# Column 0 of row blocks 2 to 15 multiplied during row block 1 in a two-layer graph kernel

### Which function is being tuned?

```python
x_drop = x * (u >= 0.1) / 0.9
x = layernorm(x + adj @ x_drop)                    # layer 1

norm = clip(norm_of_rows(x), 0, 10)                # layer 2
x_proj = tanh(norm) * x / (norm + 1e-8)
support = adj @ x_proj
n = clip(norm_of_rows(support), 0, 0.999)
out = (arctanh(n) * support / (n + 1e-8)) @ kernel + bias
return layernorm(x + out)
```

### What does the change do?

The 14 blocks of column 0 in rows 2 to 15 are taken out of their rows and become "early" steps in row 1: after the held block of column 0, three early blocks and three of row 1's remaining eleven steps take turns, and the last two early blocks stand behind the row's last held block. Each early block is summed by itself in one of two banks (`sums_both[0]` and `sums_part[3]`). VectorE turns its layer 1 half with eight transposes and adds it to `xres`; ScalarE copies its layer 2 half to `support`. In rows from 2 on, the layer 2 half of the row's sum is added to `support` by VectorE inside the turn, where ScalarE copied it before. The number of loads and of matmuls stays the same.

```diff
--- before.py
+++ after.py
@@ -41,6 +41,7 @@
 
 TURN_AFTER = 1
 COLUMN_AFTER = 5
+EARLY_RUN = 3
 FINISH_EVERY = 5
 GROUP = 2
 
@@ -88,8 +89,17 @@
         return steps
 
     for r in range(NB):
-        blocks = [("both", r, c) for c in range(r - 1)]
+        blocks = [("both", r, c) for c in range(r >= 2, r - 1)]
         blocks += [("first", r, c) for c in range(r + HELD[r], NB)]
+        if r == 1:
+            early = [("early", row, 0) for row in range(2, NB)]
+            order += blocks[:TURN_AFTER] + [("turn", 0)] + blocks[TURN_AFTER:COLUMN_AFTER] + column(0)
+            rest = blocks[COLUMN_AFTER:] + [("both", 1, 0)] + [("hold", 1, c) for c in range(HELD[1], 0, -1)]
+            while early:
+                order += early[:EARLY_RUN] + rest[:EARLY_RUN]
+                early, rest = early[EARLY_RUN:], rest[EARLY_RUN:]
+            order += rest
+            continue
         if r:
             order += blocks[:TURN_AFTER] + [("turn", r - 1)] + blocks[TURN_AFTER:COLUMN_AFTER]
             order += column(r - 1)
@@ -172,7 +182,7 @@
 
     def saved_through(r):
 
-        return 1 + 2 * r
+        return min(1 + 2 * r, 2 + r)
 
     with ExitStack() as es:
         def sb(name, shape):
@@ -216,6 +226,8 @@
         projected = [[bank[:].rearrange("p (t f) -> p t f", t=TB) for bank in pair]
                      for pair in (sums_both, sums_first)]
 
+        early_banks = [sums_both[0], sums_part[PARTS - 1]]
+
         block_loaded = [sem(f"block_loaded{i}") for i in range(SLOTS)]
         chunk_loaded = [sem(f"chunk_loaded{i}") for i in range(NT // CHUNK)]
         params_loaded = sem("params_loaded")
@@ -224,6 +236,9 @@
         row_summed = sem("row_summed")
         row_sums_saved = sem("row_sums_saved")
         row_joined = sem("row_joined")
+        early_saved = sem("early_saved")
+        early_turned = sem("early_turned")
+        support_begun = sem("support_begun")
         rows_projected = sem("rows_projected")
         projected_read = sem("projected_read")
         part_added = sem("part_added")
@@ -326,15 +341,19 @@
                                   xres[:, r * TB:(r + 1) * TB, :]).then_inc(out_stored, 16)
 
             k = 0
-            for step in order:
+            for i, step in enumerate(order):
                 r = step[1]
+                if step[0] == "early":
+
+                    act.wait_ge(block_released, uses[i][2])
+                    nc.scalar.copy(support[half(r), r // 2], early_banks[r % 2][F:P]).then_inc(early_saved, 1)
                 if step[0] == "hold" and step[2] == r:
 
                     act.wait_ge(row_summed, r + 1)
                     if r:
                         act.wait_ge(row_joined, r)
                     nc.scalar.copy(half_sum[:], sums_first[r % 2][F:P]).then_inc(row_sums_saved, 1)
-                    if r:
+                    if r == 1:
                         nc.scalar.copy(support[half(r), r // 2], sums_both[r % 2][F:P]).then_inc(row_sums_saved, 1)
                 if step[0] == "turn":
                     act.wait_ge(norm_ready, r + 1)
@@ -384,7 +403,7 @@
 
             def layer1_join(r):
 
-                dve.wait_ge(row_sums_saved, 1 if r == 0 else saved_through(r) - 1)
+                dve.wait_ge(row_sums_saved, r + 1 if r < 2 else saved_through(r))
                 if r:
                     done(V.tensor_tensor(row_sum[:], sums_both[r % 2][0:F], half_sum[:], ALU.add))
                     V.tensor_tensor(row_sum[:], sums_first[r % 2][0:F], row_sum[:], ALU.add).then_inc(row_joined, 1)
@@ -392,18 +411,33 @@
                     V.tensor_tensor(row_sum[:], sums_first[r % 2][0:F], half_sum[:], ALU.add).then_inc(row_joined, 1)
                 dve.wait_ge(row_joined, r + 1)
 
+            def turn(tiles):
+
+                for f in range(0, F, Q):
+                    for q in range(0, P, Q):
+                        last = V.transpose(turned[q:q + Q, :, f:f + Q], tiles[f:f + Q, :, q:q + Q])
+                return last
+
+            def early_end(i, r):
+                rows = slice(r * TB, (r + 1) * TB)
+                dve.wait_ge(block_released, uses[i][2])
+                turn(early_banks[r % 2][0:F].rearrange("p (t n) -> p t n", n=P)).then_inc(early_turned, 1)
+                dve.wait_ge(early_turned, r - 1)
+                done(V.tensor_tensor(xres[:, rows, :], turned[:], xres[:, rows, :], ALU.add))
+
             def layer1_end(r):
                 rows = slice(r * TB, (r + 1) * TB)
                 own = slice(0, TB)
-                for f in range(0, F, Q):
-                    for q in range(0, P, Q):
-                        last = V.transpose(turned[q:q + Q, :, f:f + Q], row_tiles[f:f + Q, :, q:q + Q])
-                done(last)
+                done(turn(row_tiles))
                 done(V.tensor_tensor(y[:, own, :], turned[:], xres[:, rows, :], ALU.add))
                 moments(y, TB)
                 done(V.tensor_scalar(base[:, 0, own], mv[:, own, 1], LN_EPS, None, ALU.add))
                 V.tensor_scalar(base[:, 1, own], mv[:, own, 1], float(F), None, ALU.mult).then_inc(root_asked, 1)
                 done(V.tensor_tensor(y[:, own, :], y[:, own, :], spread(mv[:, own, 0]), ALU.subtract))
+                if r >= 2:
+                    total = support[half(r), r // 2]
+                    V.tensor_tensor(total, sums_both[r % 2][F:P], total, ALU.add).then_inc(support_begun, 1)
+                    dve.wait_ge(support_begun, r - 1)
                 dve.wait_ge(root_ready, 2 + r + 1)
 
                 done(V.tensor_tensor(below[:, own], rooted[:, 0, own], rooted[:, 1, own], ALU.mult))
@@ -486,6 +520,8 @@
             k = 0
             touched = set()
             for i, step in enumerate(order):
+                if step[0] == "early":
+                    early_end(i, step[1])
                 if step[0] == "hold" and step[2] == step[1]:
                     layer1_join(step[1])
                 if step[0] == "turn":
@@ -523,16 +559,31 @@
                     c = step[2]
                     slot, nth, _ = uses[i]
                     pe.wait_ge(block_loaded[slot], 16 * nth)
+                if kind == "early":
+                    if r >= 4:
+                        pe.wait_ge(early_saved, r - 3)
+                        pe.wait_ge(early_turned, r - 3)
+                    pe.wait_ge(mapped, c + 1)
+                    for t in range(TB):
+                        last = nc.tensor.matmul(early_banks[r % 2][:], feats[:, t, :, :], ring[:, slot, t, :],
+                                                start=t == 0, stop=t == TB - 1)
+                    last.then_inc(block_released, 1)
                 if kind == "both":
-                    if c == 0 and r >= 2:
-
-                        pe.wait_ge(row_sums_saved, saved_through(r - 2))
+                    begin = c == (r >= 2)
+                    if begin and r == 2:
+                        pe.wait_ge(early_saved, NB - 2)
+                        pe.wait_ge(early_turned, NB - 2)
+                    if begin and r == 3:
+                        pe.wait_ge(row_sums_saved, saved_through(1))
+                    if begin and r >= 3:
                         pe.wait_ge(row_joined, r - 1)
+                    if begin and r >= 4:
+                        pe.wait_ge(support_begun, r - 3)
                     pe.wait_ge(mapped, c + 1)
                     for t in range(TB):
                         last = nc.tensor.matmul(sums_both[r % 2][:], feats[:, c * TB + t, :, :],
                                                 ring[:, slot, t, :],
-                                                start=c == 0 and t == 0, stop=c == r - 1 and t == TB - 1)
+                                                start=begin and t == 0, stop=c == r - 1 and t == TB - 1)
                     last.then_inc(block_released, 1)
                 if kind in ("first", "hold"):
                     start = c == (r + HELD[r] if r + HELD[r] < NB else NB - 1)
@@ -550,6 +601,9 @@
                     pe.wait_ge(mapped, c + 1)
                     if start and n >= PARTS:
                         pe.wait_ge(part_added, n - PARTS + 1)
+                    if start and n == PARTS - 1:
+                        pe.wait_ge(early_saved, NB - 2)
+                        pe.wait_ge(early_turned, NB - 2)
                     two_halves(sums_part[n % PARTS], 1, i, start, stop).then_inc(block_released, 1)
                 if kind == "finish":
                     rows = r
```

### What did one profiled run look like?

One profiled execution on the slowest core, in us unless ns is written; L12 is line 12 of the kernel. 1 busy time (PEld: TensorE's weight loads), 2 busy tenths in 40 slices (PEclk: granted clock), 3 DMA queues, 4 the chain that ended last, 5 costly groups with the idle time before them and its releaser, 6 DMA issues.

```text
span 973.2 us, 8646 instructions
## 1 busy us (share of the span) xinstructions
PE 921.1 (95%) x3264; PEld 344.0 (35%) x3264; DVE 318.5 (33%) x1030; ACT 52.5 (5%) x138; POOL 56.9 (6%) x49
## 2 busy tenths in 40 slices
PE   5678999999999999999999999999999999989993
PEld 1122333333333333333333343343433443434441
DVE  1130422315151514332341313303223033076775
ACT  0000000000000000000000000000000000002233
POOL 0000000000000000000000000000000000002332
PEclk9999999999999999999999999999999999999997
DMA  9999999999989999989599895997979989999970
GB/s 369 414 422 421 420 422 421 387 422 373 419 314 422 350 423 376 422 335 389 193 374 422 345 363 198 372 421 260 410 273 368 395 301 398 338 373 421 422 308 32
DMA packets 52599, 352.98 MB, mean 363 GB/s; under 512 B 6224, under 2 KB 8272, under 8 KB 10320
## 3 DMA queue, kind: packets, MB, share of 16 engines
q1 hardware_dynamic: 49824, 350.25, 90.2%
q10 hardware_dynamic: 2736, 2.20, 0.7%
HBM read 350.32 MB, written 2.10 MB: 362 GB/s over the span
## 4 chain that ended last, share of the span: by engine, by line
PE 81%; DMA 12%; SPq 3%; DVE 2%; ACT 1%; issue 1%; POOL 0%; ACTq 0%; POOLq 0%; DVEq 0%
PE sums_both L533 42%; PE sums_part L515 22%; PE sums_first L515 16%; DMA ring<-adj_dram 12%; SPq L269 2%; PE sums_both L563 1%; ACT xres L320 1%; PE sums_first L563 1%; SPq L264 1%; DVE stats L379 0%; POOL rooted L286 0%; DVE y L475 0%; DVE mv L382 0%; SPq L265 0%; DVE feats L475 0%
## 5 line engine op out<-in xcount | busy, mean ns | idle before, releaser
L533 PE MATMUL sums_both<-ring,feats 128*128 128x512 f32 x960 | 421.6, 596 | 2.8 <-DMA ring<-adj_dram 2.8
L515 PE MATMUL sums_first<-ring,feats 128*64 128x512 f32 x1088 | 251.5, 605 | 30.9 <-DMA ring<-adj_dram 30.8
L533 PEld LDWEIGHTS sums_both<-ring,feats 128*128 128x128 f32 x960 | 179.4, 190 | 244.8 <-issue 236.7
L515 PE MATMUL sums_part<-ring,feats 128*64 128x512 f32 x1088 | 240.4, 597 | 3.4 <-issue 3.4
L515 PEld LDWEIGHTS sums_first<-ring,feats 128*64 128x64 f32 x1088 | 73.3, 138 | 204.0 <-issue 139.6
L389 DVE TENSOR_TENSOR row_saved<-sums_both,row_saved 64x512 f32<-64x512 f32 x15 | 10.2, 683 | 390.4 <-ACT row_saved L336 390.4
L515 PEld LDWEIGHTS sums_part<-ring,feats 128*64 128x64 f32 x1088 | 77.7, 137 | 157.8 <-issue 156.8
L432 DVE TENSOR_TENSOR support<-sums_part,support 64x512 f32<-64x512 f32 x94 | 64.3, 684 | 141.3 <-PE sums_part L515 140.9
L296 POOL TENSOR_TENSOR rooted<-base,power 128x8 f32<-128x8 f32 x16 | 27.8, 1736 | 830.5 <-DVE base L405 830.5
L433 DVE TENSOR_TENSOR support<-sums_part,support 64x512 f32<-64x512 f32 x95 | 65.9, 694 | 3.3
L336 ACT COPY row_saved<-sums_first 64x512 f32<-64x512 f32 x16 | 9.3, 580 | 710.5 <-PE sums_first L515 710.5
(11 more groups left out here) (51 smaller groups left out, 152.9 us busy)
## 6 DMA issues: line engine op xcount, KB each, us to landing
ring<-adj_dram SPq DMA_DIRECT2D x330, 1024.0 KB, 10.2
xres<-x_dram SPq DMA_DIRECT2D x8, 256.0 KB, 15.9
support<-u_dram SPq DMA_DIRECT2D x8, 256.0 KB, 15.8
out_dram<-xres ACTq DMA_DIRECT2D x16, 128.0 KB, 6.0
selw<-selector_dram ACTq DMA_DIRECT2D x1, 32.0 KB, 3.3
selw<-weight_dram ACTq DMA_DIRECT2D x1, 32.0 KB, 3.8
bias_sb<-bias_dram ACTq DMA_DIRECT2D x1, 32.0 KB, 6.3
```

Source lines behind the costliest of these rows:

```text
L515: last = nc.tensor.matmul(bank[at:at + F], feats[:, c * TB + t, which, :], ring[:, uses[i][0], t, :], start=start and t < 2, stop=stop and ...
L533: last = nc.tensor.matmul(sums_both[r % 2][:], feats[:, c * TB + t, :, :], ring[:, slot, t, :], start=c == 0 and t == 0, stop=c == r - 1 a ...
```

### How fast was the old version?

| | before |
|---|---|
| median of the runs | 977.36 us |
| profiled execution, its own time | 975.36 us |
| its span | 973.2 us |
| TensorE (PE) busy | 921.1 us, 95% |
| VectorE (DVE) busy | 318.5 us, 33% |
| ScalarE (ACT) busy | 52.5 us, 5% |
| GpSimd (POOL) busy | 56.9 us, 6% |
| DMA moved | 352.98 MB, mean 363 GB/s |
| PE waited for `ring<-adj_dram`, 0 to 200 us | 30.8 us (`sums_first`) and 2.8 us (`sums_both`) |
| loads of adjacency blocks | 330 |

### What did the forecast say?

The first rows were taken as bound by loads, later rows by TensorE. The sum 977.4 - 6.6 + 2.5 us, with up to 1 us more won, gave about 972.6 us, range 969.5 to 976.0 us.

### Did it help?

Faster: a run takes 0.6% less time than it did.

The changed kernel is faster: 969.42 us in the median of five runs (966.85 to 973.34) against 977.32 us (974.13 to 977.43); the ratio, estimated from all runs, is 0.994 with a 95% interval of 0.9924 to 0.9957, and the quotient of the two medians alone is 0.992. Timed a second time, it took 970.68 us against 978.0 us, ratio 0.9925 (0.9907 to 0.9943). The profiled execution took 973.34 us, the slowest of the five, with a span of 970.4 us. That one is read here; its span is 2.8 us shorter than that of the profile before, where the medians differ by 7.9 us.

The account below looks back on a forecast made before the run.

Parts of the forecast that it names:

- Three early and three first blocks cover their loads, and the surplus carries rows 2 and 3: Row 1: 15.8 us of matmuls against 14.9 us of loads ends the idle time; about 8 us surplus carries rows 2 and 3.
- 6.6 us are won, and up to 1 us more: Of TensorE's 9.1 us idle from 60 to 160 us, 6.6 us go; up to 1 us more between 160 and 200 us.
- The idle time that stays at the head of row 1: Five first blocks ahead of the first early block stay bound by loads, so about 2.5 of 9.1 us stay.
- The costs of the sum: TensorE time taken per block: 3.51 us for a both block, about 1.77 us for a first or part block.
- One new wait of about 2.5 us before column 1: After row 1, late drain (3.1 us) and turn (8.3 us) outlast five first blocks (8.9 us): TensorE idles about 2.5 us.
- VectorE's drains could fail to keep up: Early blocks in row 1: 12 bank reuses each waiting 0.9 us cost 11 us, ending near 981.5 us; slower kernel given 0.08.
- the extra add hides behind GpSimd's power: In the turn, VectorE's extra add was to hide behind GpSimd's power; the sum gave it no cost.

### Why was the prediction right in direction and 3 us too high?

**The main cause.** The kernel before lost time in row blocks 1 to 4, because TensorE was held there by the loads of the adjacency. The change fills that time with 14 both blocks (multiplied with both layers' features), which need more matmul time (3.43 us) than load time (2.49 us). With half the bytes in the loads of rows 1 to 5 the kernel before took 961.6 instead of 976.7 us, so about 15 us were lost to loads there. In that setting the change no longer helps: the changed kernel with the same half loads took 967.8 us, 6.1 us more. And the other part of the change, VectorE saving the layer 2 half in place of ScalarE, made no difference when it was put in alone (ratio 0.9993, 0.9982 to 1.0004). In the profile the waits for loads between 55 and 240 us fell from 12.4 to 3.8 us.

**Three early and three first blocks cover their loads, and the surplus carries rows 2 and 3: right.** From 80 us on TensorE waits for no load up to 240 us, though the DMA engines move the same 420 to 422 GB/s until 160 us. Rows 2 and 3 used to take 39.8 us each from the join of one row's sums to the next, 16 loads of 2.49 us. In the variant with eight instead of five blocks ahead of column 1, which has no new wait, they take 38.5 us, of which about 7 us are the last two early blocks, and 35.1 us. The size of the surplus, about 8 us, isn't worked out in the prediction, and no run measured it; it was enough.

**6.6 us are won, and up to 1 us more: the term that was mis-sized.** It measured about 10 us. At the join of row 5, counting equal work (the 34.3 us of both blocks that the variant has done ahead are taken off), the variant without the new wait is 10.2 us ahead of the kernel before. The idle time that stays at the head of row 1 was right (2.5 us allowed, 2.35 us left from 60 to 80 us), and behind 160 us the windows show 1.1 us, about as allowed. What was wrong is that the sum took the shown idle time for the whole loss. From the held block of column 0 (at 69.68 us) to the join of row 5 the kernel before needs 195.8 us; with half loads it needs 184.5 us and never waits. So 11.4 us were lost there, where the rows show 8.2 us of waits, and the variant without the new wait, with 185.7 us in equal work, got 10.1 us of them back. The remaining 1.2 us is not explained by any run. The reason shows in single blocks: a first block that waits for its load is shown as 1.94 us busy and 0.55 us idle, together 2.49 us, while in a full stretch a block takes 1.71 us (two records every 0.43 us); its real loss is 0.78 us. The costs of the sum, 1.77 us for a first block and 3.51 us for a both block, are a little high in the same direction, against 1.71 and 3.43 us from start to start: each stretch of matmuls is shown as busy a little past the start of the next.

**One new wait of about 2.5 us before column 1: right in place and nearly in size, incomplete in its reason.** It measured 2.85 us in the profile. The prediction's sum was the drain of the last early block, 3.1 us, and the turn, 8.3 us, less five first blocks, 8.9 us. By these numbers the turn alone would have fitted, so that the late drains were the reason. With these drains moved ahead of the row's end, 1.99 us stayed and the kernel took 970.2 us against 970.7 us. Without them ScalarE's copy and VectorE's join still stand ahead of the 8.3 us: from the row's last matmul to the mapped features it is 10.4 us, longer than five first blocks of 1.71 us, 8.6 us. What used to cover it is a block that the change itself took away: before, the five blocks ahead of column 1 were one both block of column 0 and four first blocks. In the kernel before with half loads, where none of them waits for a load, they fill 10.64 us and there is no wait for the features. The prediction counted the five first blocks of the changed order, so that its size came out, but it did not say that the move takes the cover away. With eight blocks instead of five there, the wait was gone and the kernel took 965.3 us, 4 to 5 us less than the changed kernel.

**What the sum left out: the clock.** Behind the wait TensorE's granted clock fell to 0.50 in one profile, so that the 16 matmul records of the next two blocks took 6.62 instead of 3.65 us. The wait with its clock cost 6.0 us there, not 2.5. In two further executions with the same wait, the low clock cost about 1.5 us and nothing. A second place has the same spread: near 860 us both kernels wait 3.39 us, and the same 56 records behind it took 13.93 us before, 15.18 us in the profile after, and 12.24 us in the variant with eight blocks.

**The sum, put right.** 10.2 us are won, 2.85 us go to the wait, 0 to 3.2 us to the low clock behind it: 4 to 7 us in all, or 970 to 973 us from 977.3. The clock near 860 us moves this by 1.3 us up or 1.7 us down. With it the profiled spans come out: 4.0 us ahead at the join of row 5, less 1.25 us, is the measured 2.8 us for the changed kernel, and 10.2 us plus 1.7 us the measured 11.9 us for the variant. So about 968 us is the lowest that this sum gives. The five runs lie from 966.9 to 973.3 us; the last 1.5 us at their fast end are open, and what decides from one execution to the next whether the clock falls was not tested. That the time came out at the lower end of the range is in part luck: a gain some 3 us larger than forecast and a low clock that wasn't in the sum have opposite signs.

**VectorE's drains could fail to keep up: didn't happen.** The early matmuls had no idle time before them. An early drain is 2.56 us of transposes and 0.43 us of an add, 3.0 us in all, against a block of 3.43 us. The price of this case, near 981.5 us, left out the new wait of 2.5 us; with it the same sum gives about 984 us. That the extra add hides behind GpSimd's power held as well: VectorE's idle time for the power fell from 25.6 to 15.7 us over 16 turns, by about the 9.7 us of the adds, and the turn of row 2 takes 8.26 us as before.

### What carries over to other kernels?

When loads bind one stretch and matmuls another, moving heavy blocks, with their loads, into the load-bound stretch gains about the idle time there, not the length of the moved work. Before doing it, look at which latencies the moved blocks and the load waits had been hiding: every chain has to be measured again against what is left in front of it at the fast pace. Here a join and turn of 10.4 us stood against 10.6 us of blocks with the both block among them, and against 8.6 us without it. Size the gain by running the kernel with cheap loads, since the idle time in the rows of a stretch bound by loads is too small: 8.2 us shown, 11.4 us lost.

### What did the runs show of the hardware?

- A standstill of TensorE of 2.85 us was followed by a granted clock of 0.50 for some 6 us in one execution, by a short fall (0.71 over 5 us) in a second, and by none in a third (the one with half loads), at the same place of the order. Its cost behind the wait was 3, 1.5 and 0 us.
- Near 860 us every profile has the same wait of 3.4 us. The 56 records behind it took 12.24 us in two profiles (granted clock 1.00 from 840 to 880 us), 13.93 us in the profile before (0.96) and 15.18 us in the one after (0.91).
- Waits of about 0.55 us at many of the blocks left the clock at 1.00 from 60 to 160 us before the change. But short waits can be enough: with half loads the changed kernel waited 1.88, 0.56 and 1.92 us between 50 and 59 us, and the granted clock was 0.88 from 56 to 60 us and 0.69 from 60 to 64 us, while waits of 1.88, 0.55 and 1.56 us at the same place in the kernel before left it at 1.00.
- VectorE's transposes of eight 32 x 128 pieces took 2.51 us out of SBUF and 2.56 us out of a PSUM bank (302 and 308 ns each), so reading the bank directly cost 6 ns each.
